# Loading the second feed-forward weight behind the rows of batch 2 and the residual's rows

### What does this kernel compute?

```python
def weight_quant(w):
    scale = 1.0 / jnp.clip(jnp.mean(jnp.abs(w)), EPS, None)
    return jnp.clip(jnp.round(w * scale), -1.0, 1.0) / scale

def bitlinear(x, w):
    xq = x + jax.lax.stop_gradient(activation_quant(x) - x)
    wq = w + jax.lax.stop_gradient(weight_quant(w) - w)
    return jnp.einsum('bsd,hd->bsh', xq, wq)

def ffn(x, w1, w2):            # w1 is 2048 x 512, w2 is 512 x 2048
    h = bitlinear(x, w1)
    h = jax.nn.gelu(h, approximate=False)
    return bitlinear(h, w2)

x = x + attn(layernorm(x), ...)     # selective scan
x = x + xattn(layernorm(x), ...)    # keys and values: ctx_2048 (8 x 375 x 512), and new ones
x = x + ffn(layernorm(x), w1, w2)
```

### What does the change do?

Only SyncE's program in the tail changes. Before, the order of its issues was: first weight, second weight, residual's rows (after the waits for woT and for the stored rows), rows of batch 2 (after the wait for the norm of batch 0). After, it is: first weight, rows of batch 2, residual's rows, second weight, with the same waits in front of the same loads. Sizes, targets and the programs of the other engines stay.

```diff
                 load_x1(1, 1)
                 load_kv(1, 1)
                 sp.dma_start(raw1[:, :, :], w1.rearrange("(k p) d -> p k d", p=P)).then_inc(f_loaded[0], 16)
-                sp.dma_start(raw2[:, :, :], w2.rearrange("(k p) h -> p k h", p=P)).then_inc(f_loaded[1], 16)
+                sp.wait_ge(hx_ready, 1)
+                load_x1(2, 0)
                 sp.wait_ge(woT_ready, KD)
                 sp.wait_ge(x1_stored, 16 * B)
                 sp.dma_start(x2, x1_dram.rearrange("b t d -> t b d")).then_inc(xr_in, 16)
-                sp.wait_ge(hx_ready, 1)
-                load_x1(2, 0)
+                sp.dma_start(raw2[:, :, :], w2.rearrange("(k p) h -> p k h", p=P)).then_inc(f_loaded[1], 16)
                 period(1, 1, 2)
```

### Where does the old version spend its time?

The page is one execution under the profiler, slowest core; times in us unless marked ns, Lnnn a source line. Parts: engine busy times, 40 slices in busy tenths (PEclk is TensorE's granted clock), DMA queues, the critical chain, the costliest instruction groups (busy, mean ns, idle before and its releaser), DMA issues. The chain is left out here.

```text
span 864.2 us, 14211 instructions
## 1 busy us (share of the span) xinstructions
PE 774.3 (90%) x5104; PEld 660.5 (76%) x5104; DVE 642.3 (74%) x740; ACT 570.4 (66%) x1483; POOL 350.5 (41%) x132
## 2 busy tenths in 40 slices
PE   5879799999999999999998569696999999986996
PEld 5869699799798897997995446594988888864553
DVE  4359999999999999999999997511444434466893
ACT  2569979879879779789598773265433323248783
POOL 0018578587587696695784885000000000000000
PEclk9989899999999999999999899998999999998998
DMA  8510201102002002002003500495101100000100
GB/s 287 175 63 1 97 1 37 72 2 86 22 0 86 21 0 86 21 0 98 9 30 129 188 1 21 106 357 137 32 23 41 46 36 37 1 1 1 32 22 32
DMA packets 17692, 52.64 MB, mean 61 GB/s; under 512 B 2434, under 2 KB 3458, under 8 KB 16116
## 3 DMA queue, kind: packets, MB, share of 16 engines
q1 hardware_dynamic: 17652, 52.11, 17.9%
HBM read 48.32 MB, written 3.78 MB: 60 GB/s over the span
## 5 line engine op out<-in xcount | busy, mean ns | idle before, releaser
L998 POOL TENSOR_TENSOR h<-h,bc 128x896 f32<-128x896 f32 x126 | 349.8, 2778 | 191.7 <-DVE h L1371 126.9
L1090 ACT ACTIVATE dA<-dt,a_neg 128x111 f32<-128x111 f32 x1024 | 292.8, 376 | 44.9 <-DVE h L1371 27.7
L1371 DVE TENSOR_TENSOR_SCAN h<-dA,u 128x896 f32<-128x896 f32 x128 | 257.5, 2012 | 7.2 <-ACT dA L1090 7.0
L1208 PE MATMUL yb<-h,ident 128*128 128x224 f32 x1016 | 217.7, 364 | 34.7 <-POOL h L998 33.9
L1208 PEld LDWEIGHTS yb<-h,ident 128*128 128x128 f32 x1016 | 189.8, 194 | 55.3 <-POOL h L998 36.0
L1362 DVE TENSOR_TENSOR u<-dtx,bc 128x896 f32<-128x896 f32 x128 | 142.5, 1114 | 6.9 <-PE pre L1145 2.5
L1152 PE MATMUL pre<-hT,w_in 128*128 (+1 forms) x1024 | 119.8, 277 | 0.9 <-ACT hT L1027 0.6
L1152 PEld LDWEIGHTS pre<-hT,w_in 128*128 128x128 f32 x1024 | 119.5, 194 | 1.3 <-ACT hT L1027 0.8
L1169 PE MATMUL pre<-hid,diag 128*128 128x112 f32 x512 | 59.3, 275 | 0.0
L1169 PEld LDWEIGHTS pre<-hid,diag 128*128 128x128 f32 x512 | 59.2, 192 | 0.0
L1220 PE MATMUL pre<-w_out,ym 128*112 128x512 f32 x128 | 58.3, 598 | 0.0
(11 more groups left out here) (167 smaller groups left out, 914.9 us busy)
## 6 DMA issues: line engine op xcount, KB each, us to landing
bc<-bc_dram SPq DMA_DIRECT2D x8, 1792.0 KB, 6.5
raw<-in_L_ffn_w_dram SPq DMA_DIRECT2D x2, 4096.0 KB, 30.3
w_in<-in_L_attn_W_in_dram SPq DMA_DIRECT2D x8, 512.0 KB, 8.1
hT<-in_ctx_dram SPq DMA_DIRECT2D x4, 750.0 KB
kv<-in_ctx_dram SPq DMA_DIRECT2D x4, 750.0 KB
w_out<-in_L_attn_W_out_dram SPq DMA_DIRECT2D x1, 2048.0 KB
x<-in_x_dram SPq DMA_DIRECT2D x8, 224.0 KB, 2.5
x_dram<-x SPq DMA_DIRECT2D x8, 224.0 KB, 2.3
```

Of the source, the lines that this page charges most:

```text
L998: i = nc.gpsimd.tensor_tensor(states, states, of_states(bc[p], 1, k), ALU.mult)
L1090: i = nc.scalar.activation(dA[:, k % RA, (c * NU + n) * L + 1:(c * NU + n + 1) * L], dt[p][:, ct, 1:L], ACT.Exp, scale=a_neg[:, ct, state: ...
L1208: i = nc.tensor.matmul(yb[g % 2][:, 0:NC * L].rearrange("p (c t) -> p c t", c=NC), ident[:, :], h[:, k % RH, :, n, :], start=(q == 0 and n ...
L1371: nc.vector.tensor_tensor_scan(states, dA[:, k % RA, :], u[:, k % RU, 0:NC * NU * L], 0.0, ALU.mult, ALU.add).then_inc(scan_done, 1)
```

### What were the times without the change?

| | |
|---|---|
| Median of 3 runs | 866.2 us (863.27 to 867.24) |
| The profiled execution | 866.07 us; its span 864.2 us |
| TensorE matmuls | 774.3 us busy, 90% of the span |
| VectorE | 642.3 us, 74% |
| ScalarE | 570.4 us, 66% |
| GpSimd | 350.5 us, 41% |
| DMA | 52.64 MB, mean 61 GB/s |
| Chain that ended last | TensorE 23%, VectorE 5%, DMA 3%, ScalarE 3% of the span |
| In that chain, DMA xa<-x_dram | 3% |

### What was predicted before the run?

The prediction took the second weight's arrival, last in the queue at about 596, to bound the sums before the softmax of batch 1. 2.4 us removed less 1.4 for TensorE's restart gave 1.0 us gain: 865.2 us, range 861.0 to 868.5.

### Did it help?

Run time went up by 0.73%.

The changed kernel takes 873.43 us (median of 22 runs, 868.41 to 875.99) against 866.2 us: a ratio of 1.0073, 95% interval 1.0057 to 1.0088. It is slower by 0.73%, some 6.3 us.

A forecast was written before the change was run, and what follows sets the result against it.

The forecast's parts named there:

- The wait for the rows of batch 2 nearly goes, and the scores of batch 1 are done by 594: Hand-over to attention: VectorE's 19.40 us wait nearly goes; root, norm and scores of batch 1 finish by about 594.
- The sums over the second weight become the limit, so that little of the 19 us is gained: ScalarE's sums before the softmax of batch 1 now need the last load: 2.4 us are removed, not 19.
- The queue moves the same bytes, so its last load lands when the last one landed before, near 596, and the sums start 2.4 us earlier: SyncE's queue: second weight arrives at about 596, so the sums start at 596.2 instead of 598.58.
- TensorE's idle stretch moves in front of batch 2, and the restart there costs 1.4 us: TensorE idles after the scores of batch 1; a slow restart at batch 2's critical start gives back 1.4 us.
- The rival: the second weight's issue is held up, it lands at 602, 871 us: Issue held behind the residual's: sums start 3.4 us late, with the restart 871 us; chance of slower 0.05.

### Why was the prediction wrong: 865.2 us forecast, 873.43 measured?

The main cause is the load of the residual's rows. It lies on 112 partitions, and while it was in flight all transfers together moved at 215 to 240 GB/s, where the weights had moved at 425. Laid ahead of the second weight it slowed the end of the first weight and the second, and the sums over the second weight, on which the softmax of batch 1 and then batch 2 wait, started 3.9 us later. With only this load moved ahead, the kernel took 871.85 us (ratio to before 1.0079); with only the rows of batch 2 moved, 863.56 (0.9978); with the full change but the same residual bytes laid on 128 partitions, where the kernel no longer finds the right rows, 865.47 (0.9992). The rest of the loss is TensorE's clock: its idle stretch now lies in front of batch 2, whose start then runs at half clock and takes 3.0 us longer.

Point by point:

- *The wait for the rows of batch 2 nearly goes, and the scores of batch 1 are done by 594.* Mostly right in the first half: VectorE's idle time ahead of the rows fell from 19.40 to 6.32 us. The remainder comes from the same slow queue; with the rows alone moved it was 0.74. The scores ended only at 603.02 (600.5 on the scale of the kernel before), since the sums over the first weight waited 5.15 us for it; that cost nothing, as the second weight landed later still.
- *The sums over the second weight become the limit, so that little of the 19 us is gained.* Right: ScalarE waits 9.09 us for that weight, and TensorE in turn 6.12 us for the sums. When the sums did not wait for it, the kernel took 867.23 us instead of 873.43.
- *The queue moves the same bytes, so its last load lands when the last one landed before, near 596, and the sums start 2.4 us earlier.* This is the step that failed. The bytes and packets were the same (17652, 52.11 MB), but they took 161.7 us of the engines' time instead of 154.7. The weight landed 50.1 us after the issue of the first, where 43.7 was assumed, and the sums started 3.9 us later. The trace of the kernel before already had both rates in it: 425 GB/s while the weights ran (568 to 576 us), 197 to 216 once the residual's rows followed (580 to 590 us). Only bytes were counted, not the rate of each stretch. Nor does the row that was read as the queue still at work (131 GB/s at a share of 0.32, 595 to 600 us) show the loads that were counted: these had landed by 595.81, and what still ran were the keys of batch 2, issued at 586.05 and not in the count.
- *TensorE's idle stretch moves in front of batch 2, and the restart there costs 1.4 us.* Right in kind, too small in size: 3.0 us. The path from the softmax of batch 1 to the first projection of batch 2 grew from 4.1 to 7.1 us, at a granted clock of 0.50 to 0.53 (near 1.2 of 2.4 GHz) after 6.12 us of idling; it was 4.3 us with only the residual's rows moved, where the idle stretch lay ahead of the scores. The estimate started from eight score matmuls, which lost 0.89 us (1.84 against 0.95), and no row gives the step from there to 1.4; the slow stretch reached over the transposes and most of the products up to that projection. The clock of 0.62 that it read is the mean of a stretch that began at full clock; from 597 to 603 us it was 0.50. The Trainium skill (TensorE: Matmul & The Clock Gate, Part 1) gives the engine 1.2 GHz after idling and 2.4 GHz when busy. The trace agrees, with 0.50 after the idle stretch and 1.00 from 620 us on.
- *The rival: the second weight's issue is held up, it lands at 602, 871 us.* The size was nearly met (602.4 on the scale of the kernel before: 605.02 less the 2.56 us by which this tail began later), the reason was not. The weight was issued late, 16.0 us after the first, but the DMA engines were fully busy ahead of that (share 1.04 to 1.06 from 560 to 570 us), and with only the rows of batch 2 moved it was issued 14.8 us after the first and landed 39.8 us after it.

The sum as measured is 3.9 us from the queue and 3.0 us from the clock, 6.9 us to the start of batch 2's projection, beside 6.3 us by the ratio. The two parts come from one execution of each kernel.

### What carries over to other kernels?

A queue's "same bytes, same end" holds only if each load keeps its rate beside its neighbours: read GB/s at full DMA share, stretch by stretch, and find which load is in flight when it halves. Put such a load behind everything that someone waits for, or lay it out differently, and when a load moves ahead of others ask of all that follow it, not of the one that moved. When a wait is shortened upstream of TensorE, look where its idle time goes: in front of a critical chain it is paid a second time at the low clock (3.0 us here).

### What did the runs show of the hardware?

- A load on 112 partitions (7 for each of 16 engines, if they share it evenly) nearly halved the rate of all transfers beside it: 215 to 240 GB/s at a DMA share of 1.05 to 1.06, against 388 GB/s from 576 to 584 us of the span with the same rows on 128 partitions (215 in that stretch with 112). The Trainium skill (SBUF — State Buffer, Door 1: The DMA port swizzle) maps partitions to 16 ports in groups of four, and (DMA: Bandwidth & Descriptors, The descriptor swizzle) has each engine of a 128-partition load write one port. That two engines meet on a port when 112 partitions are shared out is a reading that would fit; no run here shows the ports. It need not be 112 alone: the kernel before moved only 248 to 263 GB/s at a share of 1.03 from 555 to 565 us too, before any of the residual's rows were issued. The keys of batch 1, on 125 partitions, were issued just ahead of the weights, so they may be the cause there; no run tried it.
- The keys, on 125 partitions, use only a third of the engines: once the other loads are done they run at 132 GB/s with a share of 0.32 (596 to 600 us in the kernel before). The Trainium skill (DMA: Bandwidth & Descriptors, Why a DMA increments its semaphore by 16 and not by 1) has a load use the largest number of engines up to 16 that divides the slowest dimension of both its sides; for 125 that works out to 5 of 16, a share of 0.31. The trace agrees. The share is as low, 0.31, in the last 5 us before the second weight lands in the changed kernel (600 to 605 us), as it is in the last 3 us before the rows of batch 2 land in the kernel before (0.32 to 0.34, 592 to 595 us): a load can wait for a few engines while the rest have nothing left to do. That these are the engines with the keys on them is inferred.
- A load is not safe from those issued behind it. Nothing ahead of the first weight changed, yet it landed 29.2 us after its issue instead of 22.7. A cause that fits is that engines that were done with their part of it went on to the slow load while others still worked on theirs. That order is inferred; that the landing returned to 24.0 us with the residual's rows on 128 partitions, and was 23.9 with only the rows of batch 2 moved, is measured.
